# Weight loads of the feed-forward part: from the SyncE queue to the GpSimd queue

## The edit

The gate/up and the down weight loads are issued by GpSimd instead of SyncE, with the same waits for the matmuls that read the buffers last. One wait is new: before the first gate matmul of each half TensorE waits for all of VectorE's work up to there. The transposes and the output stores stay with SyncE.

```diff
--- before.py
+++ after.py
@@ -1060,6 +1060,7 @@
                     tdma = [[], []]
                     pi = [0]
                     pend_q = []
+                    wt("tensor", mV, mV.v)
 
                     def flush_q():
                         if not pend_q:
@@ -1083,9 +1084,9 @@
                                          for j, qt in enumerate(qts_)]
                         pend_q.clear()
                     for ii, (io, iw) in enumerate(isl_bounds):
-                        wt("sync", mP, mP.v)
-                        t_g = dma("sync", wg_sb[:, :, 0:iw], wgts_r[:, :, io:io + iw])
-                        t_u = dma("sync", wu_sb[:, :, 0:iw], wuts_r[:, :, io:io + iw])
+                        wt("gpsimd", mP, mP.v)
+                        t_g = dma("gpsimd", wg_sb[:, :, 0:iw], wgts_r[:, :, io:io + iw])
+                        t_u = dma("gpsimd", wu_sb[:, :, 0:iw], wuts_r[:, :, io:io + iw])
                         wtt("tensor", t_g)
                         wtt("tensor", t_u)
                         pair = iw == 512
@@ -1143,8 +1144,8 @@
                         for ic in range(FIC):
                             ib = ic % 4
                             if wdma[ib]:
-                                wt("sync", mP, wdma[ib])
-                            t_wd = dma("sync", wd_sb[ib][:],
+                                wt("gpsimd", mP, wdma[ib])
+                            t_wd = dma("gpsimd", wd_sb[ib][:],
                                        wdts[P * ic:P * (ic + 1),
                                             512 * opp:512 * (opp + 1)])
                             wtt("tensor", t_wd)
```

## The program it belongs to

```python
def fp4_quant_dequant(x):               # blocks of 16 along the last dim
    xb = x.reshape(shape[:-1] + (shape[-1] // BLOCK, BLOCK))
    scale = jnp.max(jnp.abs(xb), axis=-1, keepdims=True) / 6.0
    scale = jnp.maximum(scale, jnp.float32(1e-12))
    xn = xb / scale
    idx = jnp.searchsorted(_MID, jnp.abs(xn))
    q = _GRID[idx] * jnp.sign(xn) * scale
    return q.reshape(shape)
...
gate = fp4_linear(x, w_gate)            # both operands quantized
y = fp4_linear(x, w_up)
h = jax.nn.silu(gate) * y
return fp4_linear(h, w_down)            # h quantized here
...
h = _layernorm(x, axis=-1) * (1 + cb) + sb
x = x + gb * _L0_ffn_ref(h, ...)        # 1024 -> 2816 -> 1024
```

## Where the time went without the edit

| | |
|---|---|
| time, median of 2 | 4339.34 us |
| the profiled execution's own time | 4340.91 us |
| span of its slowest core (core 1) | 4339.4 us |
| spans of all cores | 4312.7 to 4339.4 us |
| VectorE busy | 2780.1 us (64%) |
| TensorE busy | 2220.7 us (51%) |
| ScalarE busy | 1199.5 us (28%) |
| stretch 2995 to 3489 us (gate/up, first half, the most of it): VectorE busy | 327.32 of 494 us |
| the same stretch: TensorE busy | 134.37 us, granted clock 0.64 |
| stretch 3489 to 3588 us (down, first half): TensorE busy | 81.36 of 99 us, granted clock 0.90 |

### One profiled run, no edit

How to read it: one execution, slowest core, us unless ns; L and a number is a source line. 1 busy time by engine, 2 the same in 40 slices (tenths; PEclk the granted TensorE clock), 3 DMA queues, 4 the chain that set the end, 5 groups by cost and what they waited for, 6 DMA issues and landing times.

```text
span 4339.4 us, 31784 instructions; the slowest of 8 cores (4312.7 to 4339.4 us)
## 1 busy us (share of the span) xinstructions
PE 2220.7 (51%) x8558; PEld 716.0 (17%) x8558; DVE 2780.1 (64%) x3998; ACT 1199.5 (28%) x1239; POOL 240.1 (6%) x399
## 2 busy tenths in 40 slices
PE   3376667968788787866546500022222172222226
PEld 0121112212222222211111100011111131111113
DVE  0466661219999999999932489966666615666651
ACT  0011110078889898977600000000000000000000
POOL 1011110110110011000000000000000000000000
PEclk7587878989999998988855755566666586666658
DMA  6310115412222232232221110011111012111112
GB/s 181 76 49 32 67 62 130 124 40 52 67 77 56 67 73 73 56 72 64 57 88 20 25 19 10 15 29 29 29 29 29 23 55 63 29 29 29 29 26 86
DMA packets 270190, 235.25 MB, mean 54 GB/s; under 512 B 195136, under 2 KB 231360, under 8 KB 266944
## 3 DMA queue, kind: packets, MB, share of 16 engines
q1 hardware_dynamic: 232528, 112.83, 10.6%
q0 software_dynamic: 32816, 105.70, 8.5%
q10 hardware_dynamic: 4672, 14.68, 1.1%
HBM read 157.36 MB, written 46.66 MB: 47 GB/s over the span
## 4 chain that ended last, share of the span: by engine, by line
DVE 44%; PE 19%; DVEq 14%; DMA 10%; issue 5%; ACT 4%; SPq 3%; POOL 0%; ACTq 0%; POOLq 0%
DVEq L232 8%; DVEq L222 4%; PE dp_ps L1156 4%; PE bc L871 3%; PE v_ps L619 3%; SPq L131 2%; PE g_ps L1105 2%; ACT pb L804 2%; DVEq L146 2%; DMA wu_sb<-wuts 2%; DVE x_own L209 2%; DVE x_own L213 2%; DVE x_own L211 2%; DVE x_own L195 2%; DVE x_own L188 2%
## 5 line engine op out<-in xcount | busy, mean ns | idle before, releaser
L804 ACT ACTIVATE pb<-s_ps,negc 128x1024 bf16<-128x1024 f32 x1024 | 1037.5, 1230 | 116.6 <-PE s_ps L776 115.8
L1105 PE MATMUL g_ps<-wg_sb,h2q 128*128 128x512 bf16 (+1 forms) x768 | 191.1, 409 | 1268.4 <-DMA wu_sb<-wuts 1221.9
L772 PE MATMUL s_ps<-qb,kb 64*128 64x512 bf16 x1024 | 393.6, 387 | 185.0 <-ACT pb L804 118.7
L787 PE MATMUL pv_ps<-pb,vres 128*65 128x512 bf16 x992 | 413.8, 417 | 90.2 <-DVE O L838 90.2
L776 PE MATMUL s_ps<-qb,kb 64*128 64x512 bf16 x1024 | 406.6, 400 | 0.0
L1123 ACT ACTIVATE silu_sb<-g_ps 128x1024 bf16<-128x1024 f32 (+1 forms) x56 | 47.1, 841 | 1274.1 <-PE u_ps L1115 1274.1
L793 PE MATMUL pv_ps<-pb,vres 128*65 128x512 bf16 x992 | 388.4, 392 | 0.0
L1128 DVE TENSOR_TENSOR hmul<-silu_sb,u_ps 128x1024 bf16<-128x1024 bf16 (+1 forms) x56 | 55.6, 992 | 424.0 <-ACT silu_sb L1123 351.2
L1105 PEld LDWEIGHTS g_ps<-wg_sb,h2q 128*128 128x128 bf16 x768 | 82.7, 109 | 1370.8 <-issue 1304.9
L461 PE MATMUL qk_ps<-h,wqk 128*128 128x512 bf16 x768 | 212.0, 426 | 38.8 <-ACT qkst L473 23.9
L772 PEld LDWEIGHTS s_ps<-qb,kb 64*128 64x128 bf16 x1024 | 94.0, 93 | 656.1 <-issue 656.1
(11 more groups left out here) (182 smaller groups left out, 3815.9 us busy)
## 6 DMA issues: line engine op xcount, KB each, us to landing
x_own<-wgate POOLq DMA_DIRECT2D x22, 512.0 KB, 4.8
x_own<-wup POOLq DMA_DIRECT2D x22, 512.0 KB, 4.8
x_own<-wdown POOLq DMA_DIRECT2D x16, 704.0 KB, 6.1
wd<-wdts SPq DMA_DIRECT2D x88, 128.0 KB, 2.0
wg_sb<-wgts SPq DMA_DIRECT2D x10, 1024.0 KB, 5.5
wu_sb<-wuts SPq DMA_DIRECT2D x10, 1024.0 KB, 7.9
xo<-x SPq DMA_DIRECT2D x4, 2048.0 KB, 16.9
hscr<-h POOLq DMA_DIRECT2D x8, 1024.0 KB, 5.3
```

What stands on the lines that cost most here:

```text
L772: em("tensor", lambda e, kt=kt, qoff=qoff, pb=pb, sAB=sAB: e.matmul(sAB[:, 0:512], kbuf[pb][0:64, P * kt:P * (kt + 1)], qbuf[pb][0:64, qof ...
L787: em("tensor", lambda e, ktp=ktp, qs2p=qs2p, gp=gp, h0=h0: e.matmul(pv_ps[0][:, 512 * qs2p:512 * (qs2p + 1)], vres[:, ktp, 65 * h0:65 * (h ...
L804: exp_at[g] = em("scalar", lambda e, sAB=sAB, pAB=pAB: e.activation(pAB[:, 0:1024], sAB[:, 0:1024], AF.Exp, bias=negc[:], scale=0.125), mA)
L1105: em("tensor", lambda e, kc=kc, qt=qt, iw=iw, tb=tb, tbase=tbase, off=off: e.matmul(g_ps[tb][:, off:off + iw], h2q[:, kc, tbase + P * qt:t ...
```

## Measured

Faster: a run takes 5.5% less time than it did.

The changed kernel takes 4098.58 us (median of 11 runs, 4094.7 to 4131.43); the kernel before, in the runs beside it, 4340.42 us (10 runs, 4335.4 to 4377.07). The ratio is 0.945, 95% interval 0.9419 to 0.948: 241.8 us are gone. In some executions the cores of a die are granted a lower TensorE clock (0.72 to 0.75 of full speed against 0.76, in the changed kernel) and the time is up to 1.7% longer, which lifts the median of the experiments, so their shortest execution is given as well.

The account below looks back on a forecast made before the run. The prediction took VectorE's quantization as setting the pace, with stops at each weight slice. From 4339 us it took 253 us of waits and 4 us for the first down tiles, forecasting 4083 us, range 4060 to 4120.

Parts of the forecast that it names:

- VectorE sets the pace and stops at each slice: In the gate/up halves VectorE's quantization sets the pace; at a new slice it stands 24.67 us, inside a slice 3.92 us.
- The 37 us that were put for the ladder of a pair: VectorE's quantization of one pair in the gate/up halves: claimed to stay at 37 us a pair.
- 8 us of load fit under the quantization: At slice entries TensorE finishes some 20 us before VectorE starts the last pair, so 8 us of load are hidden.
- The sum, predicted 253 us for the waits: VectorE's waits in the gate/up halves: 321 − 49 − 19 = 253 us removed.
- 321 us of waits for the activation: VectorE's waits for the activation at slice entries and the second half's start, 321.4 us in 22 places, go away.
- 19 us for the second half's start: Wait left at the second half's start, about 19 us, its loads no longer queued behind the output stores.
- 49 us of waits for transposes: Waits for the transposes put in at the slice entries: about 5.2 us an entry, some 49 us in all.
- The first down tile, predicted 4 us: First down-projection weight tile of each half arrives about 2 us earlier: 4 us more gained.
- The other down loads stayed hidden: Down loads should stay hidden: a 128 KB transfer lands in 2.1 us on GpSimd's queue against 2.0 on SyncE's.
- The way to the other side: GpSimd's issues held up while VectorE works, 88 down loads adding 2.1 us each: 4524 us; chance of slower 0.02.

## Looking back

### Why the prediction was right

**The cause.** The gain is the order of issue, and not the queue. In the kernel before, a slice's weight loads stood behind the last pair's transposes in SyncE's program, and those wait for VectorE's FP4 ladder; so load, first matmuls and activation ran one after another while VectorE stood still, about 30 us at each of eight slice entries and about 18 us at two narrow ones. VectorE's idle time ahead of the product of silu and up fell from 423.9 to 181.9 us, and the kernel from 4340.42 to 4098.58 us: 242.0 and 241.8 us. With every load left on SyncE, but issued ahead of those transposes and ahead of the output stores, the idle time was 177.6 us and the shortest execution 4095.76 us, against 4094.7 us for the changed kernel. With the loads on GpSimd, but held until VectorE had ended the last pair's ladder, the kernel took 4306.24 us. In the two kernels and the four variants that were run, the shortest execution less the idle time (that of the profiled execution) gives 3911.5 to 3918.2 us: the rest of the program's time hardly moved, and this wait carries the outcome.

**That VectorE sets the pace and stops at each slice: right.** Its busy time did not change (2780.1 and 2782.0 us), and the eight full entries went from about 30 us of idle time to 3.9 + 1.3 us. The 37 us that were put for the ladder of a pair hold the 3.9 us of wait behind it; the ladder alone runs 33.5 us. No term of the sum uses it.

**That 8 us of load fit under the quantization: right, with room.** At the third slice the loads were issued at 2997.61 and were needed by TensorE at 3022.79. Even with the loads on SyncE, ahead of the last pair's transposes but behind the first pair's, and so issued 25 us after TensorE's last matmul of the slice, VectorE did not wait for them (the next matmuls began at 3026.93 and the last pair's ladder ended at 3054.12).

**The sum, predicted 253 us for the waits: 242.** The prediction took 321 us of waits for the activation away, kept 19 us for the second half's start and put in 49 us of waits for transposes. Measured: the waits for the activation fell by 351.2 - 51.9 = 299.3 us, where 302 were put; the second half's start kept 21.0 us, and the first half's start grew by 1 us. The mis-sized term is the transposes': they grew by 130.0 - 72.7 = 57.3 us. At the entry into the narrow slice the pair whose transposes are waited for is still one of full width, and the two waits were 6.07 and 6.89 us (timeline at 3312.78 and 3912.78 us), where the 49 us leave about 3.5 us each, near the 3.3 us of the waits inside the narrow slice. Another 2 us fell on one pair inside a slice (timeline at 3108.74 us), and why stays open. The forecast of 4083 us is the sum to within 1 us (4339 - 253 - 4 = 4082).

**The first down tile, predicted 4 us: 0.6.** The prediction had the first weight tile of each half's down part arrive 2 us earlier and counted that as time gained. This term was wrong. Before, the first matmul on the tile followed the end of the last ladder by 5.2 us (timeline):

```profile
...
3486.43 0.06 DVE L1074 MEMSET smallf<- 1x1 f32 x1
...
3489.13 1.93 SPq L128 DMA_DIRECT2D wd<-wdts  x4
...
3491.67 1.86 PE L1156 MATMUL dp_ps<-hq,wd 128*128 128x512 bf16 x4 [30.44 <-DMA wd<-wdts]
...
```

After, with the tile in place since long before, by 5.0 us:

```profile
...
3378.09 0.06 DVE L1075 MEMSET smallf<- 1x1 f32 x1
...
3383.09 1.44 PE L1157 MATMUL dp_ps<-hq,wd 128*128 128x512 bf16 x3 [28.99 <-issue]
...
```

So 0.24 us came of it in this half and 0.38 in the other (5.30 and 4.92 us): with the tile in place TensorE still waits, for the last transposes and then for something else that stood in the tile's shadow before (the last section). With the down loads alone on GpSimd the time did not move: ratio 0.9995 (0.9951 to 1.0038). The other down loads stayed hidden, as was forecast: from the first down matmul to VectorE's last additions of the first half it was 88.4 us before and 88.0 us after.

**The way to the other side: did not come.** It was that GpSimd's issues are held up while VectorE works, so that nothing is gained and the 88 down loads cost 185 us. GpSimd's issues were not held up for long. The view of the weight tile `wg_sb` gives the issue's own duration (min/median/max ns). In the changed kernel, where the ladder runs at the same time:

```profile
...
L128 POOL DMA_DIRECT2D wg_sb<-wgts x12: 882/1060/1494, 2873.5 to 3847.4; - x12
...
```

With the loads held until the ladder's end, VectorE idle:

```profile
...
L128 POOL DMA_DIRECT2D wg_sb<-wgts x12: 882/882/929, 2874.5 to 4104.4; - x12
...
```

Beside the ladder one issue took up to 1494 ns, without it 882 ns at the median: at most 0.6 us more, with some 14 us to spare (at the fourth slice the loads were issued at 3081.57 and 3083.40, landed some 8 us later, and were needed at 3105.50). The Trainium skill, page "SBUF — State Buffer", in its box on the trap of VectorE blocking DMAs, says that GpSimd can't write descriptors while VectorE runs an instruction in a two-port mode, and that a DMA issued on the hardware queues is free of it. The 0.6 us would fit a short hold of that kind, but no run here shows its cause, nor in which mode the ladder's instructions run. The kernel with all loads on SyncE was no faster (4095.76 us in the shortest execution against 4094.7 us).

### What to carry to other kernels

Where an engine issues both transposes or stores that wait for the slowest engine and loads that wait for something done long before, the loads wait for both, which cost 242 of 4340 us here: look at what stands ahead of a late load in its issuer's program, and not at the load's own time. Moving it to another queue and moving it up in the same one are worth the same here, and the second needs no second engine (4098.58 us on GpSimd; on SyncE 4095.76 us in the shortest execution against 4094.7 us); what counts is that the load, and the work that hangs on it, is done before the slowest engine asks for the result. The gain can be summed from the idle time ahead of the one instruction that takes up the pace again, if the wait that is left in its place (here the transposes') is read from each place by itself.

### What the runs showed that I had not expected

In the kernel with the loads on GpSimd, held until the last pair's ladder had ended, the slice loads and four transposes start together, and both land later. The second load landed 11.2 us after its issue at the median, where it took 8.1 us in the changed kernel, whose loads start some 20 us ahead of the transposes. At all ten slice entries the median of the four transposes was 6.8 to 10.1 us and the slowest 8.4 to 11.5 us, where the slowest transpose of the kernel before took 2.5 us:

```profile
...
DMA to landing us min/median/max: 2.3/2.4/11.5
```

```profile
...
DMA to landing us min/median/max: 2.3/2.4/2.5
```

(the view of the tile `hq` over the whole span, first with the loads held, then the kernel before). What the two kinds of transfer share was not isolated.

In the changed kernel the first down matmul starts 5.0 us after the last ladder's end, with its weights in place. Inside the narrow slice VectorE has both transposes of a pair 3.8 us after the ladder's end (3361.18 to 3365.00 us in the timeline). What TensorE waits for in the 1.2 us between stays open; the profile calls it issue, and no run was made on it.
